# GpSimd's scatters wait for the landing of the scatters ahead, in a fused attention and mixture-of-experts kernel

### What is the reference?

```python
x = x + tanh(g_xattn[0]) * L0_xattn(layernorm(x), ctx, ctx, mask, ...)   # 16 heads of 8
x = x + tanh(g_ffn[0])   * L0_ffn(layernorm(x), router_w, w_fc, b_fc, w_proj, b_proj)
x = x + tanh(g_xattn[1]) * L1_xattn(layernorm(x), ctx, ctx, mask, ...)   # one head of 128
x = x + tanh(g_ffn[1])   * L1_ffn(layernorm(x), W1, b1, W2, b2)          # quantized

def L0_ffn(x, router_w, w_fc, b_fc, w_proj, b_proj):
    probs = softmax(x @ router_w.T)
    topk_probs, topk_idx = top_k(probs, 2)
    topk_probs = topk_probs / sum(topk_probs)
    combine = zeros((N, 8)).at[arange(N)[:, None], topk_idx].add(topk_probs)
    h = gelu(einsum('nc,ech->neh', x, w_fc) + b_fc)          # 128 -> 512
    out = einsum('neh,ehc->nec', h, w_proj) + b_proj         # 512 -> 128
    return einsum('nec,ne->nc', out, combine)
```

### What does the change do?

`send_rows` gets a wait ahead of every fourth scatter for the tiles from 49 on: GpSimd waits until all scatters that it issued before in this chunk (or, at the chunk's first, all of the chunk ahead) have landed. `return_results` waits, ahead of a slot's first scatter, until all scatters of the slot ahead have landed. `SCATTER_LAG` is 15, `TILES` 64.

```diff
@@ send_rows(q) @@
             for k in range(2):
+                at = q % CT * 2 + k
+                if q >= TILES - SCATTER_LAG and at % 4 == 0:
+                    landed(c, at)
                 beside_products()
                 pool.indirect_dma_start(
                     tokens_to, bass.IndirectOffsetOnAxis(ap=place[:, k, q:q + 1], axis=0),
                     rows[:, c % RING, q % CT, k, :], None).then_inc(sent[c % RING], 16)
+
+        def landed(c, count):
+            if count == 0:
+                pool.wait_ge(sent[(c - 1) % RING], rows_sent(c - 1))
+            else:
+                pool.wait_ge(sent[c % RING], rows_sent(c - RING) + 16 * count)
@@ return_results(n) @@
             pool.wait_ge(to_ready, n + 1)
+            if n >= 1:
+                pool.wait_ge(returned[(n - 1) % YRING], rows_returned(n - 1))
             for r in range(row_parts(n)):
                 beside_products()
                 pool.wait_ge(y_out, row_parts_before(n) + r + 1)
```

### What did one profiled run look like?

How to read it: one execution, slowest core, us unless ns; L and a number is a source line. 1 busy time by engine, 2 the same in 40 slices (tenths; PEclk the granted TensorE clock), 3 DMA queues, 4 the chain that set the end, 5 groups by cost and what they waited for, 6 DMA issues and landing times. The chain is left out here.

```text
span 906.4 us, 19681 instructions
## 1 busy us (share of the span) xinstructions
PE 712.6 (79%) x6547; PEld 559.3 (62%) x6550; DVE 704.5 (78%) x1835; ACT 569.2 (63%) x1176; POOL 583.5 (64%) x565
## 2 busy tenths in 40 slices
PE   5998899999999997787098798989972888465435
PEld 3776777777777786566086686778761666332134
DVE  4999898898888988385186676777764799889988
ACT  4666576777766664464165566667662878578755
POOL 4675688887878787636665464655565986088810
PEclk9999899999999999899598999999995899758658
DMA  8414432232323135546178787878846933000005
GB/s 244 124 65 124 91 134 98 96 114 94 107 84 122 48 115 170 194 130 208 53 230 245 214 263 233 237 242 241 236 128 211 314 112 110 15 1 0 1 23 163
DMA packets 95427, 127.67 MB, mean 141 GB/s; under 512 B 20528, under 2 KB 65152, under 8 KB 94304
## 3 DMA queue, kind: packets, MB, share of 16 engines
q1 hardware_dynamic: 85760, 108.00, 39.5%
q0 software_dynamic: 8672, 17.99, 5.8%
q10 hardware_dynamic: 896, 0.43, 0.2%
HBM read 82.76 MB, written 43.53 MB: 139 GB/s over the span
## 5 line engine op out<-in xcount | busy, mean ns | idle before, releaser
L573 POOL DMA_INDIRECT m_results<-a_probs,e_to x142 | 147.2, 1036 | 108.3 <-ACT a_probs L806 63.1
L784 ACT ACTIVATE room<-a_ps_s,e_bias 128x512 f32<-128x512 f32 (+1 forms) x160 | 101.7, 652 | 107.5 <-PE a_ps_s L1090 47.1
L582 POOL TENSOR_TENSOR a_probs<-a_probs,a_top 128x1024 f32<-128x1024 f32 x64 | 121.9, 1905 | 58.5 <-DVE a_top L1644 57.0
L554 POOL DMA_INDIRECT m_tokens_to<-r_rows,r_place x128 | 131.7, 1029 | 34.3 <-issue 32.0
L1664 DVE CAST e_hp<-room 128x512 fp32r<-128x512 f32 (+1 forms) x160 | 67.6, 422 | 87.9 <-remote 36.8
L701 ACT ACTIVATE a_probs_t<-a_ps_pt 128x512 f32<-128x512 f32 x128 | 69.8, 592 | 85.5 <-PE a_ps_pt L990 84.7
L1666 DVE TENSOR_TENSOR e_hp<-room,e_hp 128x512 fp32r<-128x512 f32 (+1 forms) x160 | 103.1, 644 | 5.6
L974 PEld LDWEIGHTS a_ps_o<-a_vals,a_probs_t 128*64 128x64 f32 x2048 | 70.7, 142 | 30.9 <-issue 29.8
L1596 DVE TENSOR_TENSOR a_probs<-a_ps_s,a_mask 128x1024 f32<-128x1024 f32 x64 | 78.0, 1218 | 15.0 <-PE a_ps_s L871 8.5
L974 PE MATMUL a_ps_o<-a_vals,a_probs_t 128*64 128x18 f32 x2048 | 79.1, 215 | 8.8 <-issue 7.3
L1644 DVE TENSOR_REDUCE a_top<-a_probs 128x16 f32<-128x1024 f32 x64 | 77.3, 1208 | 0.1
(11 more groups left out here) (396 smaller groups left out, 1911.7 us busy)
## 6 DMA issues: line engine op xcount, KB each, us to landing
e_weights<-m_weights_to SPq DMA_DIRECT2D x80, 512.0 KB
m_weights_to<-r_parts SPq DMA_DIRECT2D x8, 1024.0 KB
room<-m_tokens_to SPq DMA_DIRECT2D x31, 264.0 KB
c_two<-m_results SPq DMA_DIRECT2D x3, 1536.0 KB, 11.8
a_ctx_in<-in_ctx_dram SPq DMA_DIRECT2D x17, 256.0 KB, 3.0
m_keys_t<-n_keys SPq DMA_DIRECT2D x16, 256.0 KB
m_values<-n_values SPq DMA_DIRECT2D x16, 256.0 KB
out_dram<-x_all SPq DMA_DIRECT2D x15, 256.0 KB, 2.3
```

The costliest lines, as they stand in the source:

```text
L554: pool.indirect_dma_start(tokens_to, bass.IndirectOffsetOnAxis(ap=place[:, k, q:q + 1], axis=0), rows[:, c % RING, q % CT, k, :], None).th ...
L573: pool.indirect_dma_start(results, bass.IndirectOffsetOnAxis(ap=to[:, v, r:r + 1], axis=0), y[:, v, r], None).then_inc(returned[v], 16)
L582: pool.tensor_tensor(probs[:, j], probs[:, j], top[:, j].unsqueeze(2).broadcast_to([P, HEADS, SEQ]), ALU.subtract).then_inc(shifted, 1)
L784: act.activation(h[:, c, at], ps_h[c][:, at], ACT.Gelu_apprx_tanh, bias=bias[:, n % ROWS, c:c + 1]).then_inc(h_sb, 1)
```

### How long did it take before?

| | |
|---|---|
| time before, median of 3 runs | 912.1 us (905.65 to 915.21) |
| the profiled execution's own time | 908.2 us |
| its span in the trace | 906.4 us |
| granted TensorE clock, mean | 0.887 |
| PE busy | 712.6 us (79%) |
| DVE busy | 704.5 us (78%) |
| POOL busy | 583.5 us (64%) |
| ACT busy | 569.2 us (63%) |
| 142 result scatters (L573), POOL | 147.2 us busy, 1036 ns each, 108.3 us idle before them |
| 128 token scatters (L554), POOL | 131.7 us busy, 1029 ns each, 34.3 us idle before them |

### Faster or slower?

Change in run time: +7.1%.

The changed kernel took 976.07 us (median of 10 runs, 968.62 to 981.09), the kernel before, run 10 times beside it, 910.48 us (904.34 to 916.19). The ratio is 1.0714, with a 95% interval of 1.067 to 1.0758: 7% slower, where 900 us had been forecast.

What follows compares the result with a forecast made beforehand. It took ScalarE's and VectorE's work, held up by GpSimd's unpaused scatters and leaving a 24.5 us hole in TensorE's work, as the bound: 912 - 13 (half the hole) + 1 (experts' end) = 900 us, range 885 to 917.

Steps and rivals of the forecast that it cites:

- What bounds the kernel there: Experts' slots, 420 to 460 us: not GpSimd's own work but ScalarE's and VectorE's, held up during 26 scatters without a pause.
- the pauses close the hole: Token scatters: the run of 26 becomes groups of four or five with pauses, which might let the held work through.
- their code or their semaphores: Guess at what of ScalarE's and VectorE's is held up while scatters are issued; bandwidth ruled out at share 0.16.
- What a result wait costs: One wait in each of 39 slots on GpSimd, estimated at 1.5 to 2 us each, from 1.26 us between scatters.
- mostly hidden: Full slot on GpSimd: 4 x 1.26 + 2 = 7 us against some 8 us; GpSimd idles 2.5 to 3 us before slot pairs.
- The ring takes the backlog: Experts' slots: the ring of eight results was to absorb GpSimd's backlog, with the waits' price mostly hidden.
- 1 to 2 us at the end of the experts: The part of the waits' price that may show once the experts end; 1 us entered the sum.
- The strongest way to the other side: Hole stays, backlog of about six slots shrinks slowly, ScalarE waits for the ring: some 920 us; slower by over 1%: 0.15.
- half of the 24.5 us: TensorE's wait before one product: half comes back if pauses free the held work, 13 us; all would give about 890.
- the eight that it counted: Waits added to GpSimd in the last 30 token scatters; about 8 us more on GpSimd for the last 16 rows.

Runs made afterwards that it cites:

- run 10: Not a label of a run: the words say that the unchanged kernel before was run 10 times beside the changed one, median 910.48 us.

### Why was the prediction wrong?

**What bounds the kernel there, and that the pauses close the hole: right.** The prediction took TensorE's hole (a wait of 24.5 us, 428 to 453 us) for work of other engines that is held up while GpSimd issues scatters without a pause. In seven of eight traces TensorE's longest wait in the experts' slots lies in the longest run of scatters (gaps under 0.6 us), wherever that run is; in the eighth there is neither such a run nor a hole. The token waits are those among the token rows, the result waits those ahead of each slot's results:

| kernel | longest run of scatters | TensorE's waits over 4.5 us in or right behind it |
|---|---|---|
| before | 26, from 414.58 us | 24.51 us |
| only the result waits | 20, from 412.39 us | 21.38 us |
| only the token waits | 34, from 437.88 us | 36.56 us |
| token waits, wait for the slot two ahead | 36, from 439.48 us | 16.63 + 10.91 + 6.36 us |
| result waits in slots 1 to 20 | 30, from 609.30 us | 19.40 + 6.99 us |
| token waits, 4 scatters a slot | 28, from 440.16 us | 12.09 + 8.00 us |
| 4 scatters a slot, no landing waits | 20, from 414.14 us | 18.18 us |
| the full change | none over 8 from 400 us on | 4.94 us |

The hole appears at 609 us where the run was moved there. So the link is shown. What exactly is held up is not: three hand-overs between ScalarE and VectorE took 6.4 to 7.8 us each in the run of 34 scatters, and no record names a cause. The prediction's guess was their code or their semaphores. The traces speak against late code: on the queues that load instructions no transfer is recorded between 422 and 460 us in the kernel before, nor between 438 and 492 us with the token waits alone, and yet both engines went on inside and behind these holes. The semaphores stay a guess.

**What a result wait costs: wrong, and this is the step that failed.** The change lets each slot's results wait until those of the slot ahead have landed. The prediction put 1.5 to 2 us on each wait and found it "mostly hidden", since a full slot would cost GpSimd 7 us against some 8 us on TensorE. Both sides of that comparison were off. The wait was 2.00 us only when nothing else was transferred; in the experts' slots it was 2.5 to 5.1 us. In three slots together, two of 512 rows and one of 256:

```profile
604.76 0.96 POOL L584 DMA_INDIRECT m_results<-a_probs,e_to  x1 [3.15 <-DVE e_to L1693]
...
614.56 1.05 POOL L584 DMA_INDIRECT m_results<-a_probs,e_to  x1 [4.37 <-DVE e_to L1693]
...
624.15 0.96 POOL L584 DMA_INDIRECT m_results<-a_probs,e_to  x1 [4.23 <-DVE e_to L1693]
...
630.26 0.96 POOL L584 DMA_INDIRECT m_results<-a_probs,e_to  x1 [3.70 <-DVE e_to L1693]
```

By the Trainium skill, page DMA: Bandwidth & Descriptors, section Anatomy of one DMA — SWDGE (gpsimd) path, a transfer of GpSimd's has a fixed part of about 2.0 us, most of it the receipt of the write. The 2.00 us that GpSimd waited in the quiet stretch, counted from the end of its last scatter's own record, are close to that; in the slots the measured wait is up to two and a half times as long. It goes with the transfers rather than with the work of the other engines: up to 688.23 us, at a transfer share of 0.69, the wait was 4.30 us, and up to 695.19, 700.34 and 707.09 us, at shares of 0.10, 0.09 and 0.14 with the slots still at work, it was 2.00, 2.72 and 2.00 us. No run took the loads away alone.

The other side of the comparison was off as well. Three such slots together took 18.8 us on average before (four such groups in 75.1 us, 559.51 to 634.61), that is about 7.5 us for a full slot (512 rows, four scatters) and half of it for a half one. GpSimd needs ten scatters for them, 12.6 us, and three landings. At the prediction's own 2 us a wait this makes 18.6 us: no reserve at all. In the kernel after, GpSimd's three waits in the group from 604.76 to 630.26 us were 4.37, 4.23 and 3.70 us, 12.3 in all, and its ten scatters took the other 13.2 of 25.5 us; four such groups took 98.57 us (580.35 to 678.92 us). A half slot pays a landing of its own (2.5 to 3.7 us) for two scatters, and the sum had been made for the full slot alone.

**The ring takes the backlog: wrong.** The prediction left GpSimd's backlog to the ring of eight slots that holds the results. A ring carries a backlog that goes again; this one could only grow, since GpSimd had become the slowest engine. With the ring full, ScalarE, VectorE and TensorE can go no faster than GpSimd: ScalarE waited 24 times and VectorE 27 times for scatters to land, 88.3 and 106.1 us in all, where the kernel before has no such wait. TensorE, busy for 69.30 of 75.10 us in the four groups before, was busy for 78.86 of 98.57 us, and its granted clock was 0.86 or 0.87 in each of them, where it had been 0.91 to 1.00 (1.00 is the level of 2.4 GHz, 0.50 that of 1.2 GHz). The four groups before together, and one group after:

```profile
559.51:634.61 75.10, 69.30 (x377) 58.99 (x377) 55.07 (x121) 49.75 (x114) 42.78 (x41) 0.96 0.81 240
...
604.76:630.26 25.50, 20.63 (x99) 17.48 (x98) 13.43 (x31) 12.66 (x29) 11.06 (x10) 0.87 0.62 184
```

**1 to 2 us at the end of the experts: wrong.** When ScalarE had gated the last slot (677 us before, 707 us after), 26 scatters of eight slots still stood in GpSimd's program, and VectorE waited 47.1 us for the results in place of 9.45 us. Of the 68.5 us by which the span grew, 37.6 us are this wait and 30 us the later end of the slots; in these 30 us the closed hole is already counted as a gain.

**The main cause** of the 7.1%, then, is that each slot's results wait for the whole landing of the slot ahead, with nothing to cover it: with the result waits alone the kernel is 5.7% slower (953.45 against 901.50 us), with the waits among the token rows alone it is unchanged (ratio 1.0012), and with the waits among the token rows and 38 result waits, each set to the slot two ahead, it is 0.8% slower (906.05 us).

**The strongest way to the other side** was named as a backlog that shrinks too slowly, at some 920 us. The mechanism was the one that came, but its price was taken from the same short landing, and the wait at the end, in which what stands in the ring is scattered, was missing from it.

**The gain was over-stated too.** The prediction counted half of the 24.5 us, put at 13 us, as gained, if the pauses let the held work through. Closing a hole of 24.5 us is not worth 24.5 us where the scatters only move: with the token waits alone it came back as one of 36.56 us. (The waits among the token rows are also seven, not the eight that it counted; the time does not hang on that.) A change that only thinned the scatters, from five to four for each slot, had a hole of 18.18 us in place of 24.51 and gained 1.1% (0.9852 to 0.9936). How much the whole hole is worth was not measured.

### What carries over to other kernels?

A wait for a transfer just issued cost its whole landing each time here: add that to the issue of the smallest group, not of the largest, and compare the sum with the pace of the slowest engine over the same work. If it leaves no reserve, no ring helps; it fills, and what is in it is drained alone at the end. Waiting for the group two ahead cost 0.8% here in place of 7.1%, but it gave no pauses either, and spreading a backlog can only be a gain where it is not made up in one run later.

### What did the runs show of the hardware?

- The landing of GpSimd's scatters of 128 rows of 512 bytes to HBM held the next one for 2.00 to 2.02 us, six times in a row, with no other traffic, and for 2.5 to 5.1 us in the slots from 520 to 680 us, with transfers at 159 to 206 GB/s.
- While GpSimd issued 34 scatters at 1.26 us each (the kernel with the waits among the token rows alone), three hand-overs between ScalarE and VectorE took 6.4 to 7.8 us each, at a share of the transfers of 0.41, 0.24 and 0.18; in the steady slots of the kernel before, from 560 us on, VectorE waited for the same instruction of ScalarE 2.6 us at most.
- SyncE's transfers were late in the same stretch: two paddings issued from 466.07 us on took it 8.40 us in all, where a pair took 1.47 us at 436.62 us, and the next transfer went out at 486.46 us.
